# A decoder layer whose quantised rows are transposed by transposing transfers instead of by TensorE

**Trace summary.** How to read it: one execution, slowest core, us unless ns; L and a number is a source line. 1 busy time by engine, 2 the same in 40 slices (tenths; PEclk the granted TensorE clock), 3 DMA queues, 4 the chain that set the end, 5 groups by cost and what they waited for, 6 DMA issues and landing times.

```text
span 531.4 us, 9491 instructions
## 1 busy us (share of the span) xinstructions
PE 523.5 (99%) x2622; PEld 423.3 (80%) x2637; DVE 459.0 (86%) x1098; ACT 295.7 (56%) x680; POOL 412.6 (78%) x519
## 2 busy tenths in 40 slices
PE   8999999999999999999999999999999999999996
PEld 7788888888878888888887788888888888888862
DVE  5898989898798769898896789999999999999886
ACT  6343343334454433333423356888888888888784
POOL 3788987877577769988875576799999999998575
PEclk9999999999999999999999999999999999999999
DMA  7236221218121111212100011122222222222113
GB/s 276 85 104 215 80 79 41 79 46 275 41 72 48 61 59 39 81 46 75 59 21 20 20 42 43 39 79 81 81 80 81 81 79 82 80 80 80 61 41 120
DMA packets 24208, 41.91 MB, mean 79 GB/s; under 512 B 4025, under 2 KB 4409, under 8 KB 24155
## 3 DMA queue, kind: packets, MB, share of 16 engines
q1 hardware_dynamic: 24155, 41.30, 24.3%
HBM read 32.90 MB, written 8.39 MB: 78 GB/s over the span
## 4 chain that ended last, share of the span: by engine, by line
PE 94%; ACT 1%; DVE 1%; issue 1%; DMA 1%; POOL 1%; SPq 0%; ACTq 0%; POOLq 0%; DVEq 0%
PE bank L1415 71%; PE bank L1627 7%; PE bank L1671 4%; PE bank L1595 3%; PE bank L1616 3%; PE bank L1567 1%; PE bank L1582 1%; PE bank L1657 1%; PE bank L1516 1%; DMA q_x<-in_wk 1%; PE bank L1636 1%; ACT wo_s L759 0%; PE bank L1435 0%; PE bank L1436 0%; PE bank L1556 0%
## 5 line engine op out<-in xcount | busy, mean ns | idle before, releaser
L1415 PE MATMUL bank<-wqh,R 128*128 128x512 f32 x384 | 131.4, 403 | 0.0
L1415 PE MATMUL bank<-wkh,R 128*128 128x512 f32 x384 | 130.2, 400 | 0.8 <-DVE wkl L897 0.8
L1415 PE MATMUL bank<-R 128*128 128x512 f32 (+1 forms) x480 | 120.6, 392 | 0.3 <-DVE R L897 0.3
L1415 PEld LDWEIGHTS bank<-R 128*128 128x128 f32 (+1 forms) x480 | 90.0, 188 | 21.6 <-DVE R L897 1.5
L1415 PEld LDWEIGHTS bank<-wkh,R 128*128 128x128 f32 x384 | 72.2, 188 | 18.0 <-DVE wkl L897 0.8
L1415 PEld LDWEIGHTS bank<-wqh,R 128*128 128x128 f32 x384 | 72.3, 188 | 17.1 <-DVE F L935 0.4
L516 ACT ACTIVATE R<-yo 128x512 fp32r<-128x512 f32 x32 | 20.2, 632 | 113.9 <-PE bank L1415 112.8
L349 POOL TENSOR_TENSOR R<-yo,R 128x512 fp32r<-128x512 f32 x32 | 41.5, 1298 | 51.5 <-ACT R L516 51.5
L1415 PE MATMUL bank<-wkl,R 128*128 128x512 f32 x192 | 75.9, 396 | 0.0
L1415 PE MATMUL bank<-wql,R 128*128 128x512 f32 x192 | 75.8, 395 | 0.0
L339 POOL TENSOR_TENSOR F<-F 128x256 f32<-128x256 f32 x64 | 57.7, 901 | 7.6 <-DVE F L935 5.8
(11 more groups left out here) (132 smaller groups left out, 1057.9 us busy)
## 6 DMA issues: line engine op xcount, KB each, us to landing
xin<-in_x SPq DMA_DIRECT2D x64, 256.0 KB, 2.7
yo<-in_x_T SPq DMA_DIRECT2D x32, 256.0 KB, 2.8
out<-yo SPq DMA_DIRECT2D x29, 256.0 KB, 2.0
q_x<-in_wk SPq DMA_DIRECT2D x4, 256.0 KB, 4.5
q_x<-in_wq SPq DMA_DIRECT2D x4, 256.0 KB, 5.6
q_x<-in_rhs_T SPq DMA_DIRECT2D x1, 1024.0 KB, 5.5
q_x<-in_wa_T SPq DMA_DIRECT2D x1, 1024.0 KB, 7.8
wv_s<-in_wv SPq DMA_DIRECT2D x1, 1024.0 KB, 5.7
```

Source lines behind the costliest of these rows:

```text
L1415: last = pe.matmul(ps, a(c), m(c), start=opens and c == 0 and k == 0, stop=closes and c == n - 1 and k == 2)
```

**Starting point.**

| what | value |
|---|---|
| median of 3 runs | 532.85 us (532.85 to 533.52) |
| the profiled execution's own time | 533.32 us |
| its span in the profile | 531.4 us |
| busy TensorE matmul / weight load | 523.5 us (99%) / 423.3 us (80%) |
| busy VectorE | 459.0 us (86%) |
| busy ScalarE | 295.7 us (56%) |
| busy GpSimd | 412.6 us (78%) |
| chain that ended last, TensorE's share | 94% |
| granted TensorE clock | full in every slice |
| DMA queue of loads and stores | 24.3% of 16 engines |

**Task.**

```python
def ffn(lhs, rhs):
    lhs_scale = maximum(max(abs(lhs), axis=2, keepdims=True), 1e-12) / 127
    rhs_scale = maximum(max(abs(rhs), axis=0, keepdims=True), 1e-12) / 127
    q_lhs = clip(round(lhs / lhs_scale), -127, 127)
    q_rhs = clip(round(rhs / rhs_scale), -127, 127)
    return (q_lhs @ q_rhs) * lhs_scale * rhs_scale

x = x + linear_attention(layernorm(x), Wq, Wk, Wv, Wo)
x = x + windowed_attention(ctx_1024, layernorm(x), W_a, W_p, V_p)
x = x + ffn(layernorm(x), rhs)
```

**Change tried.** For tiles 0 to 26 ScalarE takes the large constant off again and writes the integers as bf16 rows into a new pair of buffers in SBUF (`nq`). SyncE then issues four transfers a tile that transpose 128x128 pieces from there into `nT`, between the loads and the stores on its queue. `last_product` of such a tile waits for these four transfers. Tiles 27 to 31 keep the transposes on TensorE. Besides, the order of the operations within the step, at the seam and in the tail is another on every engine; `last_product` comes one step later, as does `score_product`, and the written-out tail begins two steps earlier. The diff is cut to the mechanism and the steps of ScalarE and TensorE; the lists of the seam and the tail, and the steps of GpSimd and VectorE, are reordered in the same way.

```diff
...
         nT = wo_s[:, 1, :].bitcast(BF16).rearrange("p (s n) -> p s n", s=2)
+        nq = wo_s[:, 3, :].bitcast(BF16).rearrange("p (s n) -> p s n", s=2)
...
+        nT_in = [sem("nT_in0"), sem("nT_in1")]
...
         LATE = NT - 3
-        LAST = NT - 2
+        LAST = NT - 4
+        BY_PE = NT - 5
...
+            def row_transposes(t):
+
+                sp.wait_ge(s["nq_set"], t + 1)
+                if t >= 2:
+                    sp.wait_ge(s["P8_done"], t - 1)
+                for c in range(DC):
+                    sp.dma_start(nT[:, t % 2, c * P:(c + 1) * P], nq[:, t % 2, c * P:(c + 1) * P],
+                                 transpose=True).then_inc(nT_in[t % 2], 16)
...
             def b_step(i):
+                if has(i, 5):
+                    row_transposes(i - 5)
...
             def quantise(t):
 
                 act.wait_ge(s["inv_set"], t + 1)
-                if t >= 2:
-                    act.wait_ge(s["P7_done"], t - 1)
+                if 2 <= t < BY_PE + 2:
+                    act.wait_ge(s["nq_set"], t - 1)
+                if t >= BY_PE + 2:
+                    act.wait_ge(s["P7_done"], t - 1 - BY_PE)
                 act.activation(u3[t % 2], c3, ACT.Copy, scale=sm_[:, t % 4, 11:12], bias=ROUND).then_inc(s["u_set"], 1)
 
+            def integers(t):
+
+                act.wait_ge(s["u_set"], t + 1)
+                if t >= 2:
+                    act.wait_ge(nT_in[t % 2], 64 * (t // 2))
+                act.activation(nq[:, t % 2, :], u3[t % 2], ACT.Copy, bias=-ROUND).then_inc(s["nq_set"], 1)
+
             def integers_out(t):
 
-                act.wait_ge(s["P7_done"], t + 1)
+                act.wait_ge(s["P7_done"], t - BY_PE + 1)
...
             def b_step(i):
                 if has(i, 2):
                     distances(i - 2)
-                if has(i, 6):
-                    integers_out(i - 6)
                 if has(i, 5):
                     quantise(i - 5)
                 if has(i, 2):
+                    gauss(i - 2)
+                if has(i, 5):
+                    integers(i - 5)
+                if has(i, 2):
                     exponent(i - 2)
-                if has(i, 2):
-                    gauss(i - 2)
-                if has(i, 4):
-                    last_norm(i - 4)
+                if has(i, 7):
+                    row_scale(i - 7)
                 if has(i, 1):
                     hidden(i - 1)
                 if has(i, 1):
                     score_scale(i - 1)
-                if has(i, -2):
-                    qT_hi(i + 2)
-                if has(i, 6):
-                    row_scale(i - 6)
+                if has(i, 4):
+                    last_norm(i - 4)
                 if has(i, 1):
                     half_tanh(i - 1)
                 if has(i, 2):
                     attT_out(i - 2)
                 if has(i, 1):
                     position(i - 1)
+                if has(i, -2):
+                    qT_hi(i + 2)
                 if has(i, 0):
                     x1T_out(i)
...
             def integer_transposes(t):
 
                 pe.wait_ge(s["u_set"], t + 1)
-                if t >= 1:
-                    pe.wait_ge(s["nT_set"], t)
-                else:
-                    pe.wait_ge(s["ml_set"], B * DC)
+                if t > BY_PE:
+                    pe.wait_ge(s["nT_set"], t - BY_PE)
...
             def last_product(t):
 
-                pe.wait_ge(s["nT_set"], t + 1)
+                if t < BY_PE:
+                    pe.wait_ge(nT_in[t % 2], 64 * (t // 2 + 1))
+                else:
+                    pe.wait_ge(s["nT_set"], t - BY_PE + 1)
...
             def b_step(i):
+                if has(i, 1):
+                    score_product(i - 1)
+                if has(i, -2):
+                    qn_transposes(i + 2)
                 if has(i, 0):
                     x1_transposes(i)
+                if has(i, 6):
+                    last_product(i - 6)
                 if has(i, 2):
                     att_transpose(i - 2)
                 if has(i, -1):
                     attention_product(i + 1)
                 if has(i, 2):
                     context_product(i - 2)
-                if has(i, 0):
-                    score_product(i)
-                if has(i, -3):
-                    qn_transposes(i + 3)
-                if has(i, 5):
-                    last_product(i - 5)
-                if has(i, 4):
-                    integer_transposes(i - 4)
...
```

More of the change, by code:

```diff
@@ L309, in drain @@
             def drain():
-                for t in range(LAST - 7, NT):
-                    store(t)
+                row_transposes(NT - 9)
+                store(NT - 11)
+                load_b(NT - 2)
+                row_transposes(NT - 8)
+                store(NT - 10)
+                load_b(NT - 1)
+                row_transposes(NT - 7)
+                store(NT - 9)
+                row_transposes(NT - 6)
+                store(NT - 8)
+                store(NT - 7)
+                store(NT - 6)
+                store(NT - 5)
+                store(NT - 4)
+                store(NT - 3)
+                store(NT - 2)
+                store(NT - 1)
             run(a_step, lambda: None, b_step, -2, drain)
@@ L455, in b_step @@
             def b_step(i):
+                if has(i, 3):
+                    norm_scale(3, i - 3, 0, "y8_set", i - 6)
                 if has(i, 7):
                     output(i - 7)
-                if has(i, 3):
-                    norm_scale(3, i - 3, 0, "y8_set", i - 6)
-                if has(i, 6):
-                    column_scales(i - 6)
                 if has(i, -3):
@@ L465, in b_step @@
                     norm_scale(2, i, 0, "e_set", i - 3)
+                if has(i, 6):
+                    column_scales(i - 6)
                 if has(i, -5):
@@ L469, in seam @@
             def seam():
-                x_lo(NT - 1)
                 k_rope(NT - 1)
                 q_rope(NT - 2)
+                x_lo(NT - 1)
                 q_rope(NT - 1)
@@ L475, in seam @@
                 head_products(0)
+                normalise_q(0)
                 head_products(1)
-                normalise_q(0)
+                normalise_q(1)
                 head_products(2)
-                normalise_q(1)
+                normalise_q(2)
                 head_products(3)
-                normalise_q(2)
+                head_products(4)
                 norm_scale(2, 0, 0, "e_set", 0)
                 normalise_q(3)
-                head_products(4)
                 head_products(5)
+                norm_scale(2, 1, 0, "e_set", 0)
                 normalise_q(4)
-                norm_scale(2, 1, 0, "e_set", 0)
                 head_products(6)
             def drain():
+                norm_scale(3, NT - 7, 0, "y8_set", NT - 10)
+                output(NT - 11)
+                normalise_q(NT - 1)
+                norm_scale(2, NT - 4, 0, "e_set", NT - 7)
+                column_scales(NT - 10)
+                norm_scale(3, NT - 6, 0, "y8_set", NT - 9)
+                norm_scale(2, NT - 3, 0, "e_set", NT - 6)
+                output(NT - 10)
+                column_scales(NT - 9)
                 output(NT - 9)
@@ L806, in seam @@
                 m_hi(0, 0, psX)
+                q_out(NT - 2)
                 k_hi(NT - 1)
-                q_out(NT - 2)
+                m_hi(0, 1, psT)
                 last_y_out(0)
                 last_y_out(1)
-                m_hi(0, 1, psT)
+                qT_hi(0)
+                q_out(NT - 1)
                 m_hi(0, 2, psK)
[L813 to L816, removed]
                 m_hi(0, 3, psQ)
                 qT_hi(1)
+                ksum_out(1, psQ)
@@ L819, in seam @@
+                context_hi(0)
+                qT_hi(2)
+                x1T_out(0)
                 m_hi(1, 0, psY[0])
-                qT_hi(2)
-                ksum_out(1, psQ)
-                x1T_out(0)
+                context_hi(1)
                 m_hi(1, 1, psY[1])
-                score_scale(0)
[L825 to L831, removed]
@@ L833, in drain @@
-            def drain():
-                integers_out(NT - 8)
+                m_hi(1, 2, psY[2])
+                hidden(0)
+                m_hi(1, 3, psY[3])
+                half_tanh(0)
+                position(0)
+                x1T_out(1)
+                qT_hi(3)
+                score_scale(0)
+            def drain():
+                distances(NT - 6)
+                gauss(NT - 6)
+                row_scale(NT - 11)
+                quantise(NT - 9)
+                exponent(NT - 6)
+                integers(NT - 9)
+                hidden(NT - 5)
+                last_norm(NT - 8)
+                attT_out(NT - 6)
+                half_tanh(NT - 5)
+                position(NT - 5)
+                x1T_out(NT - 4)
+                distances(NT - 5)
+                score_scale(NT - 5)
+                qT_hi(NT - 2)
+                gauss(NT - 5)
+                quantise(NT - 8)
```

(231 more changed lines are left out.)

28 lines of the change are left out of this document (11 added, 17 removed).

**Predicted.** TensorE was taken to set the pace at 6.82 us a tile; 27 x 0.23 = 6.2 us saved, less a small VectorE deduction and nothing for the tail, made 6 us. Predicted 527.0 us, between 523.0 and 540.0.

**Outcome.** Change in run time: -0.89%.

| what | before | after |
|---|---|---|
| median | 533.01 us (532.85 to 533.52, 5 runs) | 528.60 us (527.95 to 529.32, 5 runs) |
| ratio to before | 1 | 0.9911, 95% interval 0.9900 to 0.9921 |
| the profiled execution's own time | 533.32 us | 528.68 us |
| its span | 531.4 us | 526.6 us |
| busy TensorE matmul | 523.5 us | 519.1 us |

The change makes the kernel faster by 4.4 us. First the step, in the changed kernel's timeline of TensorE (start us, us, line, output<-inputs). L1732 are the x1 transposes, L1788 the last product, L1752 the transpose of the attention weights, L1531 the first matmul of the attention product.

The account below looks back on a forecast made before the run.

Parts of the forecast that it names:

- The sign: Whole kernel: faster by over 0.2% at chance 0.70, within 0.2% at 0.05, slower by over 0.2% at 0.25.
- the cause: Where the change acts, TensorE sets the pace; removing four bf16 transposes a tile from it saves 0.23 us a tile.
- the step: Time from one group of x1 transposes to the next on TensorE: 6.82 us a tile before, 6.6 us expected after.
- The price of a transpose group: On TensorE between last product and next x1 transposes: 0.23 us a tile, 27 x 0.23 = 6.2 us.
- The other engines: VectorE and GpSimd, busy 36.80 and 36.40 of 40 us, would allow about 6.3 us a tile; ScalarE has more room.
- The small deduction for VectorE: For VectorE at 95%, a small amount taken off the 6.2 us gain, leaving 6 us in all.
- ScalarE's new conversion out of SBUF: On ScalarE, about 0.72 us replaces a 0.58 us conversion out of PSUM: 0.14 us, off the path.
- The transfers: Four a tile on SyncE's queue, expected to land in time with some 9 us between quantisation and last product.
- The way to the other side: SyncE's queue: at 1.5 us a transfer, 7.5 us a tile, 18 us more, 551 us; slower had chance 0.25.
- The tail and the seam: Reordered tail keeps five tiles on TensorE and was given nothing; the prediction did not mention the seam.

**Why the prediction was right, and where its size was off.**

The kernel was forecast at 527.0 us with a range of 523.0 to 540.0; it takes 528.60 us, against 533.01 before. The sign, the cause and the step held. Forecast were 6 us of gain, measured are 4.4: the largest part of what is missing is in the seam and the tail, whose new orders were given nothing and cost 0.9 us of the span.

The main cause of the measured gain is that four bf16 transposes a tile left TensorE, which is busy without a gap in the second stage: a step over one tile fell from 6.82 to 6.60 us. With those transposes put back and the transfers kept, the step is 6.84 us and the kernel takes 535.38 us.

Point by point:

- **The price of a transpose group.** The prediction read 0.23 us between the last product and the next group, where the view of busy time gives the group 0.39 us, and set 27 x 0.23 = 6.2 us. This held: the step fell by 0.22 us, which makes 27 x 0.22 = 5.9 us, and put back the group cost 0.24 us. Matmuls overlap in the records, so the start of the next group is the measure and not the busy time.
- **The other engines.** They were said to allow 6.3 us a tile. At a step of 6.60 VectorE is busy 37.05 of 40 us and GpSimd 37.40, and TensorE waits for neither. The small deduction for VectorE (6.2 to 6 us in all) was not needed. ScalarE's new conversion out of SBUF was taken at 0.72 us and takes 0.63.
- **The transfers.** They were expected to land in time with 9 us to go. They do, but with less to spare: the integers are there at 434.99, the last product that needs them starts at about 444.1, and of these 9.1 us the wait for the queue, the four issues and the last landing take until about 441.5, which leaves 2.6. The Trainium skill, page "Advanced Engine Details and Errata", section "X-Bar Transpose (TRN2)", says that "TRN2 transpose DMAs are as fast as regular DMAs". The traces agree on the time to landing (2.3 us, against 2.7 for a load) and differ on the queue: a transposing transfer of 128x128 bf16 holds the issuing queue for 1.23 us, a load of 256 KB for 0.34 to 0.43 us.
- **The way to the other side.** The prediction named it as a queue that needs more than the step, from 1.5 us a transfer. The transfers take 1.23 us in the median, and with the long ones counted the queue is busy for 18.3 of 19.8 us of three steps. No row of the kernel before had a price for them, so that they came out below the limit was in part luck. The limit lies below the 1.5 us of that example: load, store and the gaps between issues take about 1.2 us a tile when the queue is full (with five transfers a tile, 7.40 us of which 6.16 are transfers), and by these rows an estimate of the limit is (6.60 - 1.2) / 4 = 1.35 us a transfer. The danger was real: with a fifth transfer a tile the kernel takes 557.07 us, 28 us more than with four.
- **The tail and the seam, the terms that were mis-sized.** "The reordered tail keeps five tiles on TensorE and I give it nothing", and the seam was not mentioned. From the attention product of the last tile to the end the kernel before takes 28.76 us, the changed one 30.06, 1.30 us more. Of this 0.86 us is not lost: the new lists bring the last product one step later, so that of tile 24 stands in the tail and no longer in the steps, and the steps gained 6.61 us where 26 groups of transposes give 5.75. The tail's own cost is what remains when the group of tile 26, which left the tail (0.22 us), is counted as well: 1.30 - 0.86 + 0.22 = 0.66 us. Two more filler matmuls, which the written-out tail has between its operations, are 0.43 of it; for the rest a longer wait for VectorE fits. This division was read from the lists and the two timelines and not tried by a run. The seam's new order costs 0.25 us, the same in the changed kernel and in the three kernels made from it.
- **The start.** The changed kernel is 0.26 us late already in the first stage, which the change leaves alone. In the four kernels that have the change that mark lies from 0.16 us ahead of the kernel before to 0.26 us behind it, so this is scatter and no effect.

The sum: 27 groups gone give 5.75 + 0.22 = 5.97 us; the tail takes back 0.66, the seam 0.25 and the scatter of the first stage 0.26. That is 4.8 us of span; the medians differ by 4.4 us.

What did not make the gain: the new orders. With them, but with all tiles transposed by TensorE, the step is 6.84 us and the kernel takes 538.70 us, slower than before. Its own tail has waits of 1.8 and 1.3 us that neither of the two kernels has in this length, so that figure does not price the new orders of the tail.

**What to carry to other kernels.**

Where one engine is busy without a gap, work moved off it is worth what lies between the starts of its neighbours in the timeline, not its busy time, and it is worth that in each step. Work handed to a DMA queue has to be priced twice: by its landing, which decides whether the reader waits, and by the time it holds the queue, which is a new engine with a step of its own; here four transfers fit and five cost 28 us. A deeper pipeline moves the lagging operation out of the steps and into the tail: the steps then look better, and the tail worse, by an operation that is made either way. So compare the two lists mark by mark before a difference between marks is called a gain or a loss.

**What the hardware showed that was not expected.**

A transposing transfer of 128x128 bf16 from SBUF to SBUF holds the issuing queue for 1.23 us in the median (1.09 to 2.55 over 108 of them), about three times as long as a load of eight times the bytes, and lands 2.3 us after its issue. It moves its 32 KB in small packets: 108 transfers raised the packets under 512 bytes from 4025 to 21305, 160 for each, and the share of the 16 DMA engines in the steps from 0.25 to 0.35 for 20 GB/s more. A store issued behind them took up to 0.58 us of the queue, where those of the kernel before took at most 0.35. And beside all this traffic TensorE's own step did not change: 6.84 us with the transfers and with the transposes on TensorE, 6.84 with the transposes alone in the same orders. In the changed kernel about every third group of four has one transfer that holds the queue up to 1 us longer than the others (groups of 5.7 to 5.9 us among those of 4.92); why stays open.
